# Expert results fetched per token column, by fetches that add where they land

### What is the reference?

```python
xn = _layernorm(x, axis=-1)
x = x + attention(xn, ...) + ffn(xn, ...)
# ffn, for T = 2048 rows
topk_idx, topk_weight = _gate(hs, gate_weight, e_score_correction_bias)   # 6 of 16
comb = jnp.zeros((T, E)).at[jnp.arange(T)[:, None], topk_idx].add(topk_weight)
for e in range(E):
    g = hs @ gate_proj[e].T
    u = hs @ up_proj[e].T
    out = out + comb[:, e:e + 1] * ((silu(g) * u) @ down_proj[e].T)
y = out + (silu(hs @ shared_gate_w.T) * (hs @ shared_up_w.T)) @ shared_down_w.T
```

### What does the change do?

The results of a tile are stored over its input rows in xs_dram. For every column the last tile that holds one of its rows is computed (a maximum over the column's largest slots, found with one transposition, one reduction and one small matmul), and the fetches of a column wait for that tile's store. The fetches of the columns 0 to 12 add to yacc as they land, with at most three in flight; those of the columns 13 to 15 go to six places, each three columns wide, and VectorE adds the places at the end. One more mark, at 7 columns, divides the tiles; three marks count only full tiles. Two of the projection jobs of the attention are issued earlier, the attention steps placed in the shared-expert stage are spread otherwise, and the last two output chunks are one.

```diff
-MARKS = (5, 9, 12, 14, 15, 16)
+MARKS = (5, 7, 9, 12, 14, 16)
+FLOORS = 3
 PARTS = 7
-READY = {0: MARKS[0] * TOP, MARKS[0] * TOP - NE + 1: MARKS[1] * TOP, MARKS[1] * TOP - NE + 1: TOK * TOP}
-DONE = {first: min(mark * TOP + NE - 1, NT) for first, mark in zip((0,) + MARKS[1:], MARKS[1:])}
+READY = {0: MARKS[0] * TOP} | {before * TOP - NE + 1: mark * TOP for before, mark in zip(MARKS, MARKS[1:FLOORS] + (TOK,))}
+DONE = {first: min(mark * TOP + NE - 1, NT) for first, mark in zip((0,) + MARKS[FLOORS - 1:], MARKS[FLOORS - 1:])}
 C_QKV, C_PROJ, C_GATE = 0, 3 * C, 4 * C
...
+LAST_FIRST = range(EARLY_JOBS, EARLY_JOBS + 2)
...
-HEADS_PLAN = {7: 2, 8: 3, 9: 2, 10: 3, 11: 2}
+HEADS_PLAN = {7: 4, 8: 4, 9: 2, 10: 1, 11: 1}
...
-OUT_CHUNKS = ((0, 4), (4, 8), (8, 12), (12, 15), (15, 16))
+OUT_CHUNKS = ((0, 4), (4, 8), (8, 12), (12, 16))
...
-GROUPS = ((0, 3), (3, 6), (6, 9), (9, 12), (12, 14), (14, 15), (15, 16))
-WIDE = 3
-FETCHES = tuple((first, last, k) for first, last in GROUPS for k in range(TOP))
-FEW, PLACES = 4, 7
-ADD_AT = {}
-for _n in range(24):
-    ADD_AT.setdefault(76 + 14 * _n // 9, []).append(_n)
-def place_of(n):
-    return n % FEW if n < 2 * FEW else n % PLACES
-def before_at(n):
-    return next((m for m in range(n - 1, -1, -1) if place_of(m) == place_of(n)), None)
-def fetched(n):
-    return sum(last - first for first, last, _ in (FETCHES[m] for m in range(n + 1) if place_of(m) == place_of(n)))
+SUMMED = ((0, 4), (4, 7), (7, 10), (10, 13))
+PLAIN = (13, 16)
+WIDE = PLAIN[1] - PLAIN[0]
+FLIGHT_BACK = 3
...
-            engine.wait_ge(added, TOP * sum(first < c1 for first, _ in GROUPS))
+            if c1 > PLAIN[0]:
+                engine.wait_ge(added, TOP)
...
-                sp.dma_start(y_dram[t * P:(t + 1) * P, :], y_s[:, t % YRING, :]).then_inc(put[t % YRING], 16)
+                sp.dma_start(xs_dram[t * P:(t + 1) * P, 0:H], y_s[:, t % YRING, :]).then_inc(put[t % YRING], 16)
...
-                if n == MARKS[1] * TOP:
+                if n == MARKS[FLOORS - 1] * TOP:
...
-            def stored(c):
-                for i in range(YRING):
-                    pool.wait_ge(put[i], 16 * len(range(i, DONE[c], YRING)))
-            for n, (first, last, k) in enumerate(FETCHES):
-                if k == 0 and first in DONE:
-                    stored(first)
-                if before_at(n) is not None:
-                    pool.wait_ge(added, before_at(n) + 1)
-                elif n >= FEW:
-                    pool.wait_ge(att_ok, 2 * B)
+            def stored(first, last):
                 for c in range(first, last):
-                    o, there = c * KEEP + k, (c - first) * H
-                    nc.gpsimd.indirect_dma_start(places[place_of(n)][:, there:there + H], None,
-                                                 y_dram[0:DONE[max(d for d in DONE if d <= first)] * P, :],
-                                                 bass.IndirectOffsetOnAxis(slot_i[:, o:o + 1], 0)).then_inc(got[place_of(n)], 16)
+                    need = pool.value_load(needs[0:1, c:c + 1], min_val=YRING + 1, max_val=NT + YRING)
+                    pool.wait_ge(needs_ok, 1)
+                    pool.wait_ge(y_sb, need)
+            def rows_of(c, k):
+                o = c * KEEP + k
+                return xs_dram, bass.IndirectOffsetOnAxis(slot_i[:, o:o + 1], 0)
+            pool.wait_ge(y_ok, NBLK)
+            pool.wait_ge(needs_ok, 1)
+            order = [(c, k, first, last) for first, last in SUMMED for k in range(TOP) for c in range(first, last)]
+            for n, (c, k, first, last) in enumerate(order):
+                if (c, k) == (first, 0):
+                    stored(first, last)
+                if n >= FLIGHT_BACK:
+                    before, choice, _, _ = order[n - FLIGHT_BACK]
+                    pool.wait_ge(summed[before], 16 * (choice + 1))
+                rows, offsets = rows_of(c, k)
+                nc.gpsimd.indirect_dma_start(yacc[:, c * H:(c + 1) * H], None, rows, offsets, compute_op=ALU.add
+                                             ).then_inc(summed[c], 16)
+            stored(*PLAIN)
+            pool.wait_ge(att_ok, 2 * B)
+            for k in range(TOP):
+                for c in range(*PLAIN):
+                    rows, offsets = rows_of(c, k)
+                    there = (c - PLAIN[0]) * H
+                    nc.gpsimd.indirect_dma_start(places[k][:, there:there + H], None, rows, offsets).then_inc(got[k], 16)
...
+            for t in range(NT - YRING, NT):
+                act.wait_ge(put[t % YRING], 16 * (t // YRING + 1))
+                act.wait_ge(y_sb, t + YRING)
+                nc.scalar.activation(idle[:, :], lane_f[:, :], ACT.Copy).then_inc(y_sb, 1)
...
+            def latest_slots():
+                pe.wait_ge(latest_ok, 1)
+                pe.wait_ge(rows_ok, 2)
+                nc.tensor.transpose(misc[0][0:TOK, 0:P], latest[:, :], ident[:, :]).then_inc(latest_ps, 1)
+            def columns_needed():
+                pe.wait_ge(until_ok, 1)
+                nc.tensor.matmul(misc[0][:, P:P + TOK], all1[0:TOK, :], udiag[:, :], start=True, stop=True,
+                                 skip_group_check=True).then_inc(until_ps, 1)
...
+                if s == UNITS - 1:
+                    for n in LAST_FIRST:
+                        qkv_job(n)
...
-                do(nc.vector.tensor_copy(whole[:, 0:2 * NE], counts[:, 0:2 * NE]))
-                do(nc.vector.tensor_scalar(whole[:, 2 * NE:], counts[:, NE:], P - 1.0, None, ALU.add))
+                do(nc.vector.tensor_copy(whole[:, 0:FLOORS * NE], counts[:, 0:FLOORS * NE]))
+                do(nc.vector.tensor_scalar(whole[:, FLOORS * NE:], counts[:, (FLOORS - 1) * NE:], P - 1.0, None, ALU.add))
...
+                nc.vector.tensor_copy(latest[:, :], area(EIGHT, KEEP * TOK).rearrange("p (c k) -> p c k", k=KEEP)[:, :, 0]
+                                      ).then_inc(latest_ok, 1)
...
+            def column_tiles():
+                dve.wait_ge(latest_ps, 1)
+                do(nc.vector.tensor_reduce(until[:, :], misc[0][0:TOK, 0:P], AX.X, ALU.max))
+                settle()
+                do(nc.vector.tensor_scalar(until_i[:, :], until[:, :], -1.0, None, ALU.add))
+                settle()
+                do(nc.vector.tensor_scalar(until_i[:, :], until_i[:, :], 7, None, ALU.logical_shift_right))
+                settle()
+                do(nc.vector.tensor_scalar(until[:, :], until_i[:, :], YRING + 1.0, None, ALU.add))
+                settle()
+                nc.vector.tensor_scalar(udiag[:, :], ident[0:TOK, 0:TOK], until[:, 0:1], None, ALU.mult).then_inc(until_ok, 1)
+            def column_needs():
+                dve.wait_ge(until_ps, 1)
+                nc.vector.tensor_copy(needs[:, :], misc[0][0:1, P:P + TOK]).then_inc(needs_ok, 1)
...
-                    dve.wait_ge(added, sums.value())
+                    for c in range(TILES * b, min(TILES * b + TILES, PLAIN[0])):
+                        dve.wait_ge(summed[c], 16 * TOP)
...
             def add_results(n):
-                first, last, _ = FETCHES[n]
-                acc = yacc[:, first * H:last * H]
-                dve.wait_ge(got[place_of(n)], 16 * fetched(n))
-                if sums.value():
-                    dve.wait_ge(added, sums.value())
-                if parts.value():
-                    dve.wait_ge(norm_ok, parts.value())
-                nc.vector.tensor_tensor(acc, acc, places[place_of(n)][:, 0:(last - first) * H], ALU.add).then_inc(added, 1)
...
-                for n in ADD_AT.get(t, ()):
-                    add_results(n)
...
-            for i, _ in enumerate(late):
-                if i % 2:
-                    add_results(sums.value())
-            for n in range(sums.value(), len(FETCHES)):
+            for _ in late:
+                pass
+            for n in range(TOP):
                 add_results(n)
```

More of the change, by code:

```diff
@@ L206, in build @@
         xs_dram = nc.dram_tensor("xs_dram", [NT * P, XW], F32).ap()
-        y_dram = nc.dram_tensor("y_dram", [NT * P, H], F32).ap()
         yacc = at("yacc", [P, TOK * H])
@@ L223, in build @@
         slot_i = at("slot_i", [P, KEEP * TOK], I32)
+        until_i = at("until_i", [TOK, 1], I32)
+        udiag = at("udiag", [TOK, TOK], F32R)
+        needs = at("needs", [1, TOK], I32)
         w_row = at("w_row", [1, RT], I32)
@@ L268, in build @@
         interT = at("interT", [HALF, 2, 2 * P])
-        gat = at("gat", [P, FEW - 1, WIDE * H])
+        gat = at("gat", [P, 3, WIDE * H])
         assert cursor[0] <= after_t, cursor[0] - after_t
@@ L301, in build @@
         put = [sem(f"put{i}") for i in range(YRING)]
-        got = [sem(f"got{i}") for i in range(PLACES)]
+        summed = [sem(f"summed{c}") for c in range(PLAIN[0])]
+        got = [sem(f"got{i}") for i in range(TOP)]
+        latest_ok, latest_ps, until_ok, until_ps, needs_ok = (
+            sem("latest_ok"), sem("latest_ps"), sem("until_ok"), sem("until_ps"), sem("needs_ok"))
         added = sem("added")
@@ L327, in build @@
```

(37 more changed lines are left out.)

### What did one profiled run look like?

One profiled execution on the slowest core, in us unless ns is written; L12 is line 12 of the kernel. 1 busy time (PEld: TensorE's weight loads), 2 busy tenths in 40 slices (PEclk: granted clock), 3 DMA queues, 4 the chain that ended last, 5 costly groups with the idle time before them and its releaser, 6 DMA issues.

```text
span 510.1 us, 7330 instructions
## 1 busy us (share of the span) xinstructions
PE 419.3 (82%) x1981; PEld 321.3 (63%) x1981; DVE 359.3 (70%) x582; ACT 228.9 (45%) x614; POOL 229.1 (45%) x221
## 2 busy tenths in 40 slices
PE   5699987884979999999998999996886299969800
PEld 5598876764947666676776777674663277647500
DVE  2548941378699898899999999998620055558961
ACT  3533433121654444654577656643562054634400
POOL 2601175665437767671000000068757534566662
PEclk9559988899999999999999999999997689998965
DMA  7999925465716555567733333355676455454473
GB/s 192 342 350 390 413 107 176 161 243 178 234 60 205 187 189 190 161 212 210 194 110 93 107 100 113 99 169 147 188 191 171 128 140 143 137 167 147 128 216 89
DMA packets 65957, 91.55 MB, mean 179 GB/s; under 512 B 8448, under 2 KB 57344, under 8 KB 65664
## 3 DMA queue, kind: packets, MB, share of 16 engines
q1 hardware_dynamic: 54144, 63.02, 40.2%
q0 software_dynamic: 9216, 25.96, 16.4%
q10 hardware_dynamic: 2560, 2.10, 1.6%
HBM read 43.48 MB, written 47.57 MB: 179 GB/s over the span
## 4 chain that ended last, share of the span: by engine, by line
PE 62%; issue 11%; DVE 11%; ACT 5%; another core or an unknown queue 4%; POOL 2%; DMA 2%; SPq 2%; POOLq 0%; DVEq 0%; ACTq 0%
PE gate L923 21%; PE ps_y L946 16%; PE ps_y L939 5%; PE up L913 4%; PE misc L793 3%; PE misc L822 2%; PE ps_y L882 2%; PE misc L973 2%; PE gate L860 2%; PE up L860 1%; SPq L402 1%; DVE prod L1021 1%; PE ps_y L822 1%; DMA yacc<-x 1%
## 5 line engine op out<-in xcount | busy, mean ns | idle before, releaser
L923 PE MATMUL gate<-wrec,xgT 128*128 x444 | 154.0, 470 | 3.2 <-DVE inter_s L1432 2.7
L562 POOL DMA_INDIRECT xs_dram<-xrow,slot_i x96 | 107.1, 1116 | 67.5 <-DMA xs_dram<-xrow,slot_i 25.1
L946 PE MATMUL ps_y<-wrec,interT 88*128 x444 | 115.5, 383 | 0.1
L582 POOL DMA_INDIRECT gat<-y_dram,slot_i x50 | 54.9, 1098 | 134.5 <-DMA y_dram<-y_s 102.7
L923 PEld LDWEIGHTS gate<-wrec,xgT 128*128 128x128 f32 x444 | 77.2, 194 | 28.8 <-issue 5.5
L1432 DVE SCALAR_TENSOR_TENSOR inter_s<-gate,xg,gate_s 128x176 f32<-128x176 f32 x111 | 43.5, 392 | 72.9 <-ACT gate_s L687 33.1
L946 PEld LDWEIGHTS ps_y<-wrec,interT 88*128 88x128 f32 x444 | 76.4, 192 | 7.3 <-issue 0.9
L707 ACT ACTIVATE y_s<-ps_y 128x256 f32<-128x256 f32 x108 | 41.4, 383 | 61.6 <-PE ps_y L946 36.4
L939 PEld LDWEIGHTS ps_y<-ident,inter_s 128*88 128x88 f32 x222 | 25.7, 124 | 66.0 <-issue 48.4
L939 PE MATMUL ps_y<-ident,inter_s 128*88 128x128 f32 x222 | 43.3, 278 | 28.7 <-issue 17.5
L687 ACT ACTIVATE gate_s<-gate 128x176 f32<-128x176 f32 x111 | 35.4, 319 | 69.1 <-PE gate L923 46.9
(11 more groups left out here) (200 smaller groups left out, 664.9 us busy)
## 6 DMA issues: line engine op xcount, KB each, us to landing
xg<-xs_dram SPq DMA_DIRECT2D x111, 136.0 KB
y_dram<-y_s SPq DMA_DIRECT2D x111, 128.0 KB
xs_dram<-zrow SPq DMA_DIRECT2D x1, 9384.0 KB, 34.4
wrec<-wexp SPq DMA_DIRECT2D x14, 608.0 KB
xs_dram<-zrow SPq DMA_DIRECT2D x14, 408.0 KB
xn_dram<-xrow SPq DMA_DIRECT2D x8, 256.0 KB
qkv<-xn_dram SPq DMA_DIRECT2D x8, 256.0 KB
xs_dram<-xrow,slot_i POOLq DMA_INDIRECT x96
```

What stands on the lines that cost most here:

```text
L562: nc.gpsimd.indirect_dma_start(xs_dram[0:DONE[max(d for d in DONE if d <= c)] * P, :], bass.IndirectOffsetOnAxis(slot_i[:, o:o + 1], 0), x ...
L582: nc.gpsimd.indirect_dma_start(places[place_of(n)][:, there:there + H], None, y_dram[0:DONE[max(d for d in DONE if d <= first)] * P, :], b ...
L923: last = nc.tensor.matmul(guA[t % 2][:, 0:2 * I], xgT[:, t % 2, k * P:(k + 1) * P], wrec[:, bass.ds(record + k * 2 * I, 2 * I)], start=(k ...
L946: last = nc.tensor.matmul(ps_y[:, t % 2 * 2 * H:t % 2 * 2 * H + H], interT[:, t % 2, k * P:(k + 1) * P], wrec[0:HALF, bass.ds(record + KT ...
```

### How fast was the old version?

| | us |
|---|---|
| median of 3 runs | 516.49 |
| range of the runs | 515.74 to 518.69 |
| the profiled execution's own time | 511.83 |
| its span | 510.1 |
| TensorE busy | 419.3 (82%) |
| VectorE busy | 359.3 (70%) |
| ScalarE busy | 228.9 (45%) |
| GpSimd busy | 229.1 (45%) |

### What did the forecast say?

The prediction took the tile loop on the vector engine and TensorE, with gaps from gather bursts, then the final gathers, to bound the kernel. Its sum was 516.5 minus 16.5, giving 500 us, range 484 to 518 us.

### Faster or slower?

Slower: a run takes 0.69% more time than it did.

The changed kernel takes 511.9 us (median of 34 runs), the kernel before 512.84 us (median of 34 runs beside it). The ratio of after to before is 1.0069, with a 95% interval of 1.0042 to 1.0097. The ratio takes only the executions within 1.5% of each kernel's fastest, and since those of the kernel before scatter from 504 to 519 us (two lie higher), that keeps just 13 of its 34. By the medians of all executions the changed kernel is 0.2% faster. So there is no gain of the forecast's size, and which of the two is ahead, by less than 1%, is not settled.

What follows compares the result with a forecast made beforehand.

Steps and rivals of the forecast that it cites:

- about 15 us back in the tile loop: Tile loop from 334 us: about 15 us of TensorE's 23 us idle time expected back.
- little at the end: After the last used tile: eighteen gathers take 8 us longer but start at most 15 us earlier; nothing to 5 us better.
- the burst of back-to-back fetches: Twenty gathers issued back to back on GpSimd, read as holding up result stores and instruction supply; TensorE idle 14.0 of 35 us.
- the condition in the sum for the end: At the end: gain of nothing to 5 us holds only if accumulating fetches are done by the last used tile.
- the start, which was put at 280 us: In the tile loop: 78 of 96 fetches can begin around 280 us instead of 334 us, three in flight.
- The danger that the forecast named: Adding fetches landing at three times 2.71 us: 78 take 211 us, kernel ends near 532 us; slower by over 0.5%: 0.18.

### Why the forecast missed

The forecast was 500 us, 3% faster: about 15 us back in the tile loop and little at the end. Measured were medians of 511.9 us after and 512.8 us before, so the gain did not come; the ratio of 1.0069 to the kernel before points to a loss of under 1%, and so small a difference is not settled either way. That 511.9 us lies inside the forecast's range of 484 to 518 us is luck: it got there by another way than the forecast gave.

The main cause: the change frees the tile loop, and GpSimd takes its place as what ends last. The 78 adding fetches stand in one row on GpSimd from 315.4 to 476.4 us, one every 2.07 us, and 18 plain ones follow to 501.1 us; before, the last fetch was issued by 501.5 us, behind the loop. Three runs show that the end follows this row. With a row that starts 31.5 us later, and whose last fetch starts 27.2 us later, the kernel took 543.5 us, 31.6 us more; GpSimd also stood some 10 us for the last tile there. With 65 adding fetches in place of 78 (one choice of six left out) the last one starts 22.2 us sooner and the kernel took 488.5 us, 23.4 us less. With 78 copies (the sums left out), one every 1.89 us, the last one starts 13.0 us sooner and it took 499.8 us, 12.1 us less. Freeing the loop further brought nothing: with the normalisation moved so that the last tile wasn't held, the loop ended at 454 us in place of 483 us and the kernel took 512.0 us. That the last fetch starts within 0.5 us of the last one before is a coincidence: these runs move it freely.

- The forecast held that the burst of back-to-back fetches cost the tile loop its gaps, and expected 15 us back. The first was right, and 15 us was too little: the loop can end at 454 us where it ended at 484 us. How much of these 30 us is the burst's isn't shown, as no run separates it from the other parts of the change (the additions that left VectorE, the projection jobs moved forward, the new marks). The gaps do go when fetches are spread out, in the kernel before too (14.0 us of TensorE's idle time between 385 and 420 us became 0.1 us, though the kernel then took 531.8 us, as VectorE's additions waited for the later fetches). They come back when copies take the place of adding fetches and follow each other every 1.46 us on average (13.5 of 70 us idle), and go again with copies every 1.89 us and two in flight in place of three (0.3 of 62 us). The gaps don't need VectorE's additions, since neither of these two runs has them in the loop. What exactly a burst holds up is not settled: the profile names an unknown queue as the releaser, or none. The Trainium skill ("DMA: Bandwidth & Descriptors", section "Queues, rings and completion order") says that a DMA engine goes round its queues by whole packets. The page of the profile counts 9,216 packets on the queue of gathers and scatters before and 16,704 after for the same 25.96 MB, so an adding fetch moves in 96 more packets, and smaller ones. That could make it gentler, but the copies every 1.89 us have the large packets of before, 9,216 in all, and no gaps.
- The step that failed is the condition in the sum for the end, that the adding fetches would be done by the time the last used tile is stored. The sum gave them no time of their own on GpSimd. An adding fetch takes 1.54 us to issue where a plain one takes 0.95 us, with 0.30 us to the next; while VectorE is full of the attention's products, up to 361 us, it is mostly 2.2 to 2.4 us. Only 4.2 us of the row is waiting for landings, so three in flight was not what paced it. The 18 plain fetches then started at 476.7 us, 27 us after TensorE had stopped at 449 us.
- The same condition also needed the start, which was put at 280 us in place of 315.4 us, with no working. The four columns of the first group wait together, and in the trace VectorE has begun the middle product of 64 of the 111 tiles when their wait ends, so even these columns wait for a late tile; before, it was 72 tiles at the first fetch. Against fixed counts the computed ones are worth much (31.5 us of start), against the kernel before only 19 us (315.4 in place of 334.4 us). By an estimate from the measured pitches, 2.4 us up to 361 us and 1.96 us after it, a row that starts at 280 us ends near 448 us, just before TensorE's stop; so the late start alone was enough to break the condition.
- The danger that the forecast named, a row of 78 fetches at 2.7 us from 283 us that ends at 494 us and the kernel at 532 us, had the right shape, a row that outlasts the loop, and the wrong reason. It was priced by landing: measured are 3.9 us to land in the median, hidden by three in flight, and 2.07 us of pitch from GpSimd's issue. The row started 32 us later and was 0.63 us a fetch shorter, and so ended at 476 us.

### What carries over to other kernels?

When a change takes work from the engine that is full, lay out the whole row of work on the engine that receives it: first start, pitch, count, and what queues behind. Here that was 315.4 + 78 x 2.07 + 18 x 1.36 us, which gives 501 us and says at once that the gain of the loop ends in a wait. A burst of gathers can cost the loop beside it by its pace, with the same bytes, so try a slower one (here two copies in flight and one every 1.89 us, in place of three and one every 1.46 us); and a fetch that adds is paid for by the engine that issues it, not only by the transfer.

### What did the runs show of the hardware that was not expected?

An indirect fetch of 128 KB that adds on landing took GpSimd 1.54 us to issue, one that copies 0.95 us; they landed 3.9 us and 2.9 us after their start (medians). The fetches of the changed kernel beside VectorE's attention and after it, from the timeline:

```profile
356.01 2.27 POOL L586 DMA_INDIRECT yacc<-xs_dram,slot_i  x1 [0.30 <-issue]
358.59 2.40 POOL L586 DMA_INDIRECT yacc<-xs_dram,slot_i  x1 [0.30 <-issue]
361.29 1.54 POOL L586 DMA_INDIRECT yacc<-xs_dram,slot_i  x1 [0.30 <-issue]
363.13 1.54 POOL L586 DMA_INDIRECT yacc<-xs_dram,slot_i  x1 [0.30 <-issue]
```

VectorE is busy for 26.02 of the 28 us from 334 to 362 us and for 4.39 of the 23 us after that. The Trainium skill ("SBUF — State Buffer", section "Who interferes with whom") says that a VectorE instruction with two SBUF inputs contends with a GpSimd instruction that reads SBUF, and infers that such an instruction leaves GpSimd's writing of descriptors alone. The issue here takes some 0.7 to 0.9 us longer while VectorE does two-input products one after another. Being busy is not enough: beside a reduction and a reciprocal (334.2 to 337.1 us) two fetches took 1.54 and 1.56 us. So the fetch seems to pay for the products, but no run takes them away, and whether it pays by reads or by writes no run shows.

Two copies in flight were faster than three. The same 78 copies took 499.8 us with two and 512.5 to 543.9 us with three; with two TensorE is idle for 0.3 of 62 us between 318 and 380 us, with three, in the execution that was traced, for 13.5 of 70 us between 315 and 385 us.
